# Gathers sixteen ahead and transposes a step sooner in a software pipeline of 32 steps

## The chip, the cores and the metric

The kernel runs on one NeuronCore of a Trainium2 chip. The metric is the device time of one execution in microseconds (us). Five queues of instructions work side by side and meet only at semaphores: TensorE (PE, its weight loads PEld), VectorE (DVE), ScalarE (ACT), GpSimd (POOL) and SyncE (SP), which here issues DMAs. GpSimd issues the indirect DMAs that gather rows of the tables.

## The reference, cut to what matters

```python
e = jnp.stack([tbl_0[ids[:, 0]], ..., tbl_31[ids[:, 31]]], axis=1)   # 2048 x 32 fields x 16
x0 = xk = e
for W in (W0, W1, W2):                                                # hk = 32, then 64, 64
    xk = relu(einsum('bmd,bhd,mhk->bkd', x0, xk, W))                  # k = 64
    outs.append(sum(xk, axis=2))
z = concatenate(outs, axis=1)
h = concatenate([z, dense_ctx], axis=1)
h = relu(h @ W_top1 + b_top1); h = relu(h @ W_top2 + b_top2)
y = h @ W_top3
```

Three layers form, for every sample and every one of the 16 embedding dimensions, all products of a field of x0 with a row of xk, and sum them with weights. A small network of three matrix products follows.

## The kernel before, in words

The batch is cut into 16 tiles of 128 samples, and each tile into two steps (the even and the odd embedding dimensions), so there are 32 steps of 1024 columns. Tile i feeds steps 2i and 2i+1. Tiles are counted from 0 here, so tile 8 is the ninth.

**What one step costs.** DVE forms products (`product`, line 429) of a stationary operand in PSUM (`tr`, the partner rows, for layer 0; `x_ps` and `s_ps` for layers 1 and 2) with rows of x0 in SBUF (`rep_a`, `rep_b`), and writes each into one of four slots (`slot`). PE multiplies each slot with weights into a bank `acc` (line 505). A step has 2 products for layer 0, 7 for layer 1 and 6 for layer 2, 15 in all. GpSimd makes a few products itself (`pool_prod`, line 386: two tiles for layer 1 in one instruction, four for layer 2 in another), and issues 16 gathers (line 365). ACT turns `acc` into the operands of the next layer (`x_sb`, line 657; the copy with swapped halves `s_sb`, line 669; into PSUM `x_ps`, line 678, and `s_ps`, line 685).

**The order of a step s.** PE runs layer 1 of step s, layer 0 of step s+1, layer 2 of step s-1. DVE makes the products in the same order, with the sums `z01` (line 439) in even steps from 2 on and `z2` (line 446) in every fourth step from 5 on (5, 9, 13, ...). So the layer-0 products of step s+1, which read `tr`, are made in step s.

**The turning of a tile.** Before the layer-0 products of step 2i can be made, this chain has to run:
1. GpSimd gathers the 32 fields of tile i into `emb` (two buffers, each free again once the tile two before has been transposed). In step s it issues the 16 gathers of half tile s+4, after the products for layer 2 of step s and for layer 1 of step s+1.
2. PE transposes `emb` into `tr` (`transpose`, line 491, 8 instructions). `TURN_IN_SECOND` sets where: in step 2i-2, in layer 2, ahead of its slot 2 (slot 5 for i = 2). Tile 1 is turned in step 1, in layer 1, ahead of slot 0 (`TURN_IN_FIRST`).
3. ACT copies `tr` to `x0t` (`take_x0t`, line 615).
4. SP stores it to DRAM (`store_rows`, lines 233 and 236, five DMAs a step), and, in `turned_rows`, waits until it has landed, loads `rep_a` of step 2i (line 250), loads `partner` of step 2i in 16 DMAs (`load_partner`, line 265), and stores the other half for step 2i+1. `partner` of step 2i+1 is loaded in the next step, once `partner` has been read.
5. ACT copies `partner` to `tr` (`show_partner`, line 630) and squares 32 of its rows (line 642), and DVE can go.

`rep_b` (line 255) of step s+1 is loaded in step s, once the four x products of layer 2 are made. SP issues in program order, as every engine does, so a wait in SP's queue holds back every DMA behind it. DRAM holds the rows of four steps; `rep_a` has three buffers, `rep_b` two, `partner` and `x0t` one.

Of the kernel before, what the change touches and what calls it, by code (L numbers as in the profile page):

```python
# [11 lines left out]
B, M, D, H = 2048, 32, 16, 64  # L12
NLAYER = 3
TILES = B // P
STEPS = 2 * TILES
# [18 lines left out]
         1: (("x", 0, 2), ("x", 2, 2), ("x", 4, 2), ("x", 6, 2), ("s", 2, 2), ("s", 4, 2), ("s", 6, 2)),  # L34
         2: (("x", 0, 2), ("x", 2, 2), ("x", 4, 2), ("x", 6, 2), ("s", 0, 2), ("s", 2, 2))}
X_SLOTS = 4
TURN_IN_FIRST = {1: (1, 0)}
TURN_IN_SECOND = {s: (s // 2 + 1, 5 if s == 2 else 2) for s in range(2, STEPS - 2, 2)}
IDS = 4
F1, F2 = 512, 256  # L40
NB = B // CH
# [10 lines left out]
def x_slots_end(layer, s):  # L52
    return FIRST_SLOT[layer, s] + X_SLOTS
# [4 lines left out]


def turned(s):  # L60
    return 1 + sum(at <= s for at in TURN_IN_FIRST) + sum(at < s for at in TURN_IN_SECOND)


def row_field(r):
# [5 lines left out]
                       for lo, hi, shift in ((0, g, 0), (g, P // QUAD, 1)) if lo < hi)  # L70
SINGLE_BLOCKS = tuple((g, i, i + 1, int(i >= g)) for g in range(P // QUAD) for i in range(QUAD // FB))
PATTERN_COPIES = 3 * (P // QUAD) - 1
SECOND_TILE_LEAD = 28


def partner_row(p):
# [5 lines left out]
def cin(nc, dense_t, ids, tables, w_top1, b_top1, w_top2, b_top2, w_top3, w0_pair, w0_swap,  # L82
        w0_own, w1, w2, rows_dram, z_dram, out):
    ctx = ExitStack()
    with ctx:
# [128 lines left out]
        def _(sp):  # L214
# [51 lines left out]
                                 .rearrange("p c n -> p (c n)"), partner_rows(s, lo, hi, shift))\  # L266
                        .then_inc(partner_in, 16)

            def turned_rows(i):

                store_rows(2 * i)
                sp.wait_ge(rows_stored[0], 16 * ROWS_DMAS * (i + 1))
                for g in range(len(GROUPS)):
                    load_a(2 * i, g)
                load_partner(2 * i)
                store_rows(2 * i + 1)

            def store_z01(i):
# [32 lines left out]
            for s in range(1, STEPS - 1):  # L311
                if s in TURN_IN_FIRST:
                    turned_rows(TURN_IN_FIRST[s][0])
                if s % 2 == 1 and s + 2 < STEPS:
                    load_partner(s + 2)
                if s % 2 == 0:
                    store_z01(s // 2 - 1)
                if s % 4 == 1 and s >= 5:
                    store_z2((s - 5) // 4)
                sp.wait_ge(slot_full, x_slots_end(2, s - 1))  # L320
                sp.wait_ge(pool_full[2], s)
                load_b(s + 1)
                if s in TURN_IN_SECOND:
                    turned_rows(TURN_IN_SECOND[s][0])
                elif s % 2 == 1 and s + 2 < STEPS:
                    for g in range(len(GROUPS)):
                        load_a(s + 2, g)
                if s % 2 == 0 and s // 2 - 1 + IDS < TILES:
                    load_ids(s // 2 - 1 + IDS)

            sp.wait_ge(slot_full, slots_end(2, STEPS - 3))
            sp.dma_start(z_all[H:H + D, 1, :], dense_t).then_inc(mlp_in, 16)
# [20 lines left out]
        @block.gpsimd  # L353
        def _(pool):
            def gather(i, ms):

                pool.wait_ge(ids_in[i % IDS], 16 * (i // IDS + 1))
                if i >= 2:
                    pool.wait_ge(transposed, i - 1)
                if i == 2:  # L360
                    pool.wait_ge(rows_spread, M // FB + 1)
                    for h in range(2):
                        pool.wait_ge(partner_spread[h], PATTERN_COPIES)
                for m in ms:
                    nc.gpsimd.indirect_dma_start(  # L365
                        emb[i % 2][:, m, :], None, tables[m][:, :],
                        bass.IndirectOffsetOnAxis(ap=ids_sb[:, i % IDS, m:m + 1], axis=0),
                    ).then_inc(gathered[i % 2], 16)

            def gather_half(n):  # L370

                if n < 2 * TILES:
                    gather(n // 2, range(M // 2 * (n % 2), M // 2 * (n % 2 + 1)))

            def products(layer, s):

# [13 lines left out]

            nc.gpsimd.memset(ident[:, :], 0.0).then_inc(ident_made, 1)
            pool.wait_ge(ident_made, 1)
            nc.gpsimd.affine_select(out=ident[:, :], in_=ident[:, :], compare_op=ALU.not_equal, fill=1.0,
                                    base=0, pattern=[[-1, P]], channel_multiplier=1).then_inc(ident_made, 1)
            gather(0, range(M))
            gather(1, range(SECOND_TILE_LEAD))
            products(1, 0)
            gather(1, range(SECOND_TILE_LEAD, M))
            for s in range(STEPS):
                if s < 3:  # L400
                    products(1, s + 1)
                products(2, s)
                if s >= 3 and s + 1 < STEPS:
                    products(1, s + 1)
                gather_half(s + 4)

        @block.vector
        def _(dve):
# [73 lines left out]
        def _(pe):  # L482
# [84 lines left out]
            for s in range(STEPS + 1):  # L567
                if s < STEPS:
                    layer_of(1, s, TURN_IN_FIRST.get(s, (None, None)), s)
                if 1 <= s < STEPS - 1:  # L570
                    layer_of(0, s + 1)
                if s >= 1:
                    layer_of(2, s - 1, TURN_IN_SECOND.get(s, (None, None)), s + 1)

            pe.wait_ge(mlp_in, 16 * 3)
            pe.wait_ge(z_early_in, 32)
# [31 lines left out]
        def _(act):  # L608
# [122 lines left out]
            show_x(1, 1, (1, 0))  # L731
            show_s(1, 1, (1, 0))
            keep_x(2, 0)
            take_x0t(1)
            keep_s(2, 0)
            keep_relu01(1, 0)
            for s in range(1, STEPS + 1):
                if s >= 2:
                    keep_relu2(s - 2)
                if s + 1 < STEPS:  # L740
                    show_partner(s + 1)
                    square(s + 1)
# [82 lines left out]
```

## Time and profile before

| | |
|---|---|
| median of 3 runs | 1314.67 us (1314.54 to 1316.08) |
| profiled execution, its own time | 1318.52 us |
| its span, first to last instruction | 1316.7 us |
| mean granted TensorE clock | 0.974 of full speed |
| DVE busy | 1114.0 us, 85% |
| PE busy | 1168.5 us, 89% |
| GpSimd busy | 917.7 us, 70% |
| ACT busy | 842.7 us, 64% |
| DMA, mean over the span | 134 GB/s |

The page counts an engine as busy from the start of an instruction to its end. PE's matmuls are pipelined and their ends are modelled, so its share says little on its own. DVE's share is that of an engine that sits in a steady loop of 32 steps with a head and a tail in which it has nothing to do. The rows further down show where it pauses inside the loop.

### The profile page before, as it was taken

Reading aid. Unit: us, or ns where it says so; the run is one execution under the profiler, and the core shown is the slowest. Engines: PE = TensorE matmul, PEld = TensorE weight load, DVE = VectorE, ACT = ScalarE, POOL = GpSimd, SP = SyncE. Lnnn points to the kernel's source line nnn. Section 1 sums busy time; section 2 is a strip of 40 time slices with the busy share of each in tenths; the row PEclk is TensorE's granted clock in tenths of the full one; section 3 lists DMA queues with packets and bytes.
Section 4 is the critical chain, followed back from the end, with each engine's and each line's share of the span. In section 5 each row is a group of like instructions: output and inputs, shape, how many; then the busy total and the mean of one; then the engine's idle time right before and its main releaser. Section 6 shows DMA issues by size and latency. Waiting matters only on the chain. (4 is left out here: it accounts for less than half of the span.)

```text
span 1316.7 us, 14285 instructions
## 1 busy us (share of the span) xinstructions
PE 1168.5 (89%) x5056; PEld 371.3 (28%) x5056; DVE 1114.0 (85%) x521; ACT 842.7 (64%) x894; POOL 917.7 (70%) x582
## 2 busy tenths in 40 slices
PE   0577989999899989999998999989999999999998
PEld 0322222323222222323222222323222222322343
DVE  0376979999899989999899989999899989999810
ACT  0556757686767657686766757686767667687432
POOL 7767887787777777887777787777777777544200
PEclk9988989999999999999899999999899989999999
DMA  2525263543525363544524363543525263533100
GB/s 48 163 83 162 96 197 134 181 152 133 188 77 165 108 198 133 182 152 138 191 75 148 119 197 133 182 152 130 197 74 165 105 197 133 180 148 104 39 6 1
DMA packets 88496, 176.68 MB, mean 134 GB/s; under 512 B 20740, under 2 KB 67588, under 8 KB 72280
## 3 DMA queue, kind: packets, MB, share of 16 engines
q1 hardware_dynamic: 72040, 171.53, 37.3%
q0 software_dynamic: 16384, 4.23, 3.8%
q8 instruction: 40, 0.66, 0.2%
q14 instruction: 32, 0.26, 0.1%
HBM read 156.28 MB, written 19.41 MB: 133 GB/s over the span
## 5 line engine op out<-in xcount | busy, mean ns | idle before, releaser
L505 PE MATMUL acc<-slot,w_sb 128*64 128x512 f32 x3840 | 889.0, 608 | 48.3 <-DVE slot L429 47.4
L365 POOL DMA_INDIRECT emb<-in_tbl,ids_sb x512 | 484.7, 947 | 152.5 <-issue 147.7
L505 PEld LDWEIGHTS acc<-slot,w_sb 128*64 128x64 f32 x3840 | 264.3, 139 | 659.4 <-issue 443.1
L386 POOL TENSOR_TENSOR pool_prod<-s_sb,rep_b 128x4096 f32<-128x4096 f32 x32 | 286.6, 8957 | 139.3 <-ACT s_sb L669 71.5
L429 DVE TENSOR_TENSOR slot<-x_ps,rep_a 128x2048 f32<-128x2048 f32 x128 | 286.7, 2280 | 29.3 <-ACT x_ps L678 25.8
L429 DVE TENSOR_TENSOR slot<-x_ps,rep_b 128x2048 f32<-128x2048 f32 x128 | 286.5, 2279 | 0.0
L669 ACT ACTIVATE s_sb<-x_sb 32x1024 f32<-32x1024 f32 x256 | 270.1, 1055 | 15.5 <-issue 11.4
L429 DVE TENSOR_TENSOR slot<-s_ps,rep_a 128x2048 f32<-128x2048 f32 x98 | 220.7, 2279 | 9.2 <-PE acc L505 4.8
L505 PE MATMUL acc<-pool_prod,w_sb 128*64 128x512 f32 x768 | 179.5, 603 | 13.7 <-POOL pool_prod L386 8.7
L429 DVE TENSOR_TENSOR slot<-tr,rep_a 128x2048 f32<-128x2048 f32 x62 | 139.0, 2283 | 58.0 <-issue 32.6
L657 ACT ACTIVATE x_sb<-acc 64x512 f32<-64x512 f32 x256 | 151.4, 591 | 26.2 <-PE acc L505 22.8
L386 POOL TENSOR_TENSOR pool_prod<-s_sb,rep_a 128x2048 f32<-128x2048 f32 x32 | 146.7, 4585 | 27.7 <-issue 27.6
L429 DVE TENSOR_TENSOR slot<-s_ps,rep_b 128x2048 f32<-128x2048 f32 x64 | 143.2, 2278 | 0.0
L693 ACT ACTIVATE relu<-x_sb 64x1024 f32<-64x1024 f32 x64 | 127.2, 1988 | 18.3 <-DVE z L439 17.5
L630 ACT ACTIVATE tr<-partner 128x1024 f32<-128x1024 f32 x30 | 32.1, 1069 | 150.1 <-DMA partner<-rows_dram 150.1
L685 ACT ACTIVATE s_ps<-s_sb 128x1024 f32<-128x1024 f32 x64 | 69.0, 1078 | 72.9 <-DVE slot L429 72.9
L505 PEld LDWEIGHTS acc<-pool_prod,w_sb 128*64 128x64 f32 x768 | 55.1, 139 | 128.0 <-issue 108.7
L678 ACT ACTIVATE x_ps<-x_sb 128x1024 f32<-128x1024 f32 x64 | 65.5, 1023 | 31.9 <-DVE slot L429 31.1
L709 ACT ACTIVATE relu<-acc 64x512 f32<-64x512 f32 x64 | 67.9, 1060 | 25.0 <-PE acc L505 24.3
L505 PE MATMUL acc<-squares,w_own_sb 32*64 32x512 f32 x124 | 39.0, 706 | 35.2 <-ACT squares L642 34.4
L491 PE MATMUL tr<-ident,emb 128*64 128x128 f32 x128 | 18.3, 288 | 45.6 <-DMA emb<-in_tbl,ids_sb 45.6
L615 ACT ACTIVATE x0t<-tr 64x1024 f32<-64x1024 f32 x16 | 16.3, 1020 | 49.3 <-PE tr L491 49.3
(61 smaller groups left out, 242.3 us busy)
## 6 DMA issues: line engine op xcount, KB each, us to landing
rep_b<-rows_dram SPq DMA_DIRECT2D x64, 1024.0 KB, 6.6
rep_a<-rows_dram SPq DMA_DIRECT2D x62, 1024.0 KB, 7.2
rows_dram<-x0t SPq DMA_DIRECT2D x128, 128.0 KB
partner<-rows_dram SPq DMA_DIRECT2D x480, 32.0 KB
emb<-in_tbl,ids_sb POOLq DMA_INDIRECT x512
w_sb<-in_W SPq DMA_DIRECT2D x2, 512.0 KB
rows_dram<-x0t SPq DMA_DIRECT2D x32, 32.0 KB
z_dram<-z SPq DMA_DIRECT2D x16, 64.0 KB
```

The source lines that it names most:

```text
L365: nc.gpsimd.indirect_dma_start(emb[i % 2][:, m, :], None, tables[m][:, :], bass.IndirectOffsetOnAxis(ap=ids_sb[:, i % IDS, m:m + 1], axis= ...
L386: nc.gpsimd.tensor_tensor(pool_prod[layer][:, :, :, :], s_sb[layer][:, :, :].unsqueeze(2).broadcast_to([P, 2, n, CH]), rep_tiles(s, t, n), ...
L429: nc.vector.tensor_tensor(slots[n % NSLOT][:, :, 0:width, :], x[:, :, :].unsqueeze(2).broadcast_to([P, 2, width, CH]), rep_tiles(s, t, wid ...
L491: last = nc.tensor.transpose(tr[0:H, half, P * j:P * (j + 1)], of[:, P * j + half:P * (j + 1):2], ident[:, :])
L505: last = nc.tensor.matmul(bank[H * c:H * c + H, :], weight, moving[:, c, :], start=start, stop=stop)
L630: nc.scalar.activation(partner_ps[s][:, :, :], partner[:, :, :], ACT.Copy).then_inc(partner_shown, 1)
L657: last = nc.scalar.activation(x_sb[layer][H * half:H * half + H, c, :], bank[H * c:H * c + H, :], ACT.Relu)
L669: last = nc.scalar.activation(s_sb[layer][QUAD * quad:QUAD * (quad + 1), :, :], x_sb[layer][of:of + QUAD, :, :], ACT.Copy)
L678: nc.scalar.activation(x_ps[:, :, :], x_sb[layer][:, :, :], ACT.Copy).then_inc(x_ready[layer], 1)
L685: nc.scalar.activation(s_ps[:, :, :], s_sb[layer][:, :, :], ACT.Copy).then_inc(s_ready[layer], 1)
L693: nc.scalar.activation(relu01[H * layer:H * layer + H, :, d:d + 2 * DC].rearrange("k b d -> k d b"), x_sb[layer + 1][0:H, :, :].rearrange( ...
L709: last = nc.scalar.activation(relu2[H * half:H * half + H, :, d:d + DC].rearrange("k b d -> k d b"), bank[H * c:H * c + H, :].rearrange("k ...
```

## The change

The same instructions run on the same data; only places in the queues differ.

- **Gathers.** `gathers_issued(s)` replaces `gather_half(s + 4)`. GpSimd issues 16 gathers in each of steps 0 to 3, 18 in each of steps 4 to 11, and 16 from step 12 on, so that by the end of step 11 it stands sixteen gathers (half a tile) ahead of where it stood.
- **Start.** GpSimd makes its first product after 20 gathers of the second tile, where it made it after 28 (`SECOND_TILE_LEAD`). Tile 1 is turned ahead of slot 2 of layer 1, not slot 0, and ACT takes its `x0t` after `keep_s(2, 0)` and `keep_relu01(1, 0)`.
- **Tiles 2 to 7.** They are turned in the same step as before, in layer 2, ahead of slot 5 (tile 2, as before), 3, 1, 0, 0, 0, where it was slot 2 for tiles 3 to 7. For the three at slot 0 ACT takes `x0t` ahead of `keep_x(1, s + 1)`, and SP stores the rows before it waits for and issues the load of `rep_b`, and loads `partner` ahead of `rep_a`.
- **Tiles 8 to 15.** They are turned in step 2i-3 (13, 15, ..., 27), ahead of slot 5 of layer 2, not in step 2i-2 ahead of slot 2. SP stores both halves in that step, and from step 13 on loads `partner` and `rep_a` of step s+2 in every step s, also the even ones.
- **Ids.** SP loads those of a tile at the end of an odd step, one step sooner.

```diff
-TURN_IN_FIRST = {1: (1, 0)}
-TURN_IN_SECOND = {s: (s // 2 + 1, 5 if s == 2 else 2) for s in range(2, STEPS - 2, 2)}
+TURN_IN_FIRST = {1: (1, 2)}
+TURN_SLOT = {2: 5, 4: 3, 6: 1}
+TURN_IN_SECOND = {s: (s // 2 + 1, TURN_SLOT.get(s, 0)) for s in range(2, 13, 2)}
+TURN_A_STEP_AHEAD = {s: ((s + 3) // 2, 5) for s in range(13, STEPS - 4, 2)}
+AHEAD = 16
...
+def gathers_issued(s):
+    return min(M * TILES, M // 2 * (s + 5) + min(AHEAD, max(0, 2 * (s - 3))))
...
-SECOND_TILE_LEAD = 28
+SECOND_TILE_LEAD = 20
...
-            def turned_rows(i):
+            def turned_rows(i, ahead_of_b=None):
                 store_rows(2 * i)
+                if ahead_of_b is not None:
+                    sp.wait_ge(slot_full, x_slots_end(2, ahead_of_b - 2))
+                    sp.wait_ge(pool_full[2], ahead_of_b - 1)
+                    load_b(ahead_of_b)
                 sp.wait_ge(rows_stored[0], 16 * ROWS_DMAS * (i + 1))
+                if ahead_of_b is not None:
+                    load_partner(2 * i)
                 for g in range(len(GROUPS)):
                     load_a(2 * i, g)
-                load_partner(2 * i)
+                if ahead_of_b is None:
+                    load_partner(2 * i)
                 store_rows(2 * i + 1)
...
-                if s % 2 == 1 and s + 2 < STEPS:
+                if (s % 2 == 1 or s > max(TURN_IN_SECOND)) and s + 2 < STEPS:
                     load_partner(s + 2)
...
-                sp.wait_ge(slot_full, x_slots_end(2, s - 1))
-                sp.wait_ge(pool_full[2], s)
-                load_b(s + 1)
-                if s in TURN_IN_SECOND:
-                    turned_rows(TURN_IN_SECOND[s][0])
-                elif s % 2 == 1 and s + 2 < STEPS:
+                if TURN_IN_SECOND.get(s, (0, 1))[1] == 0:
+                    turned_rows(TURN_IN_SECOND[s][0], s + 1)
+                else:
+                    sp.wait_ge(slot_full, x_slots_end(2, s - 1))
+                    sp.wait_ge(pool_full[2], s)
+                    load_b(s + 1)
+                    if s in TURN_IN_SECOND:
+                        turned_rows(TURN_IN_SECOND[s][0])
+                if (s % 2 == 1 or s > max(TURN_IN_SECOND)) and s + 2 < STEPS:
                     for g in range(len(GROUPS)):
                         load_a(s + 2, g)
-                if s % 2 == 0 and s // 2 - 1 + IDS < TILES:
-                    load_ids(s // 2 - 1 + IDS)
+                if s in TURN_A_STEP_AHEAD:
+                    for half in range(2):
+                        store_rows(2 * TURN_A_STEP_AHEAD[s][0] + half)
+                if s % 2 == 1 and s // 2 + IDS < TILES:
+                    load_ids(s // 2 + IDS)
...
-            def gather_half(n):
-                if n < 2 * TILES:
-                    gather(n // 2, range(M // 2 * (n % 2), M // 2 * (n % 2 + 1)))
+            def gathers(lo, hi):
+                for i in range(lo // M, (hi + M - 1) // M):
+                    gather(i, range(max(lo - M * i, 0), min(hi - M * i, M)))
...
-                gather_half(s + 4)
+                gathers(gathers_issued(s - 1), gathers_issued(s))
...
             keep_x(2, 0)
-            take_x0t(1)
             keep_s(2, 0)
             keep_relu01(1, 0)
+            take_x0t(1)
...
+                if TURN_IN_SECOND.get(s, (0, 1))[1] == 0:
+                    take_x0t(TURN_IN_SECOND[s][0])
                 if s + 1 < STEPS:
                     keep_x(1, s + 1)
-                    if s in TURN_IN_SECOND and s > 2:
+                    if s in (4, 6):
                         take_x0t(TURN_IN_SECOND[s][0])
                         show_x(1, s + 1, (2, s - 1))
                         keep_s(1, s + 1)
...
+                if s in TURN_A_STEP_AHEAD:
+                    take_x0t(TURN_A_STEP_AHEAD[s][0])
                 if s < STEPS:
                     keep_relu01(1, s)
```

PE, the transposes of tile 8 (`L491`/`L512`, which read `emb0`). Before they stand in layer 2 (weights `w2_sb`) of step 14, two slots in:

```order
L505 MATMUL acc0<-pool_prod2,w2_sb 64x512 x8
L505 MATMUL acc0<-slot3,w2_sb 64x512 x4
L505 MATMUL acc0<-slot0,w2_sb 64x512 x4
L491 MATMUL tr<-ident,emb0 64x128 x8
L505 MATMUL acc0<-slot1,w2_sb 64x512 x4
L505 MATMUL acc0<-slot2,w2_sb 64x512 x4
```

Now they stand one slot before the end of layer 2 of step 13, with layer 1 of the next step behind them:

```order
L526 MATMUL acc1<-slot3,w2_sb 64x512 x4
L526 MATMUL acc1<-slot0,w2_sb 64x512 x4
L512 MATMUL tr<-ident,emb0 64x128 x8
L526 MATMUL acc1<-slot1,w2_sb 64x512 x4
L526 MATMUL acc0<-slot2,w1_sb 64x512 x4
L526 MATMUL acc0<-slot3,w1_sb 64x512 x4
```

They moved up by 15 rows, past 12 slots.

SP's queue over steps 13 and 14, before (from the load of `rep_b` for step 14 on; the first stores of `x0t` are those of step 16):

```order
L255 DMA rep_b0<-rows_dram 128x2048 x2
L250 DMA rep_a0<-rows_dram 128x2048 x2
L281 DMA z_dram<-z01 128x128
L255 DMA rep_b1<-rows_dram 128x2048 x2
L233 DMA rows_dram<-x0t 64x4x128 x4
L236 DMA rows_dram<-x0t 64x128
L250 DMA rep_a1<-rows_dram 128x2048 x2
L265 DMA partner<-rows_dram 8x1024 x16
L233 DMA rows_dram<-x0t 64x4x128 x4
L236 DMA rows_dram<-x0t 64x128
```

SP's queue over the same two steps now:

```order
L263 DMA rep_b0<-rows_dram 128x2048 x2
L258 DMA rep_a0<-rows_dram 128x2048 x2
L241 DMA rows_dram<-x0t 64x4x128 x4
L244 DMA rows_dram<-x0t 64x128
L241 DMA rows_dram<-x0t 64x4x128 x4
L244 DMA rows_dram<-x0t 64x128
L227 DMA ids_sb<-in_ids 128x32
L273 DMA partner<-rows_dram 8x1024 x16
L296 DMA z_dram<-z01 128x128
L263 DMA rep_b1<-rows_dram 128x2048 x2
L258 DMA rep_a1<-rows_dram 128x2048 x2
```

The ten stores of tile 8 stand in step 13, and the `partner` and `rep_a` of step 16 in step 14, `partner` ahead of that step's `rep_b`.

GpSimd's queue at the start, before and then now (60 and 52 gathers ahead of the first product):

```order
L365 DMA emb<-in_tbl,ids_sb 128x16 x60
L386 TENSOR_TENSOR pool_prod<-s_sb,rep_a 128x2048
L365 DMA emb<-in_tbl,ids_sb 128x16 x4
L386 TENSOR_TENSOR pool_prod<-s_sb,rep_a 128x2048
L386 TENSOR_TENSOR pool_prod<-s_sb,rep_b 128x4096
L365 DMA emb<-in_tbl,ids_sb 128x16 x16
```

```order
L386 DMA emb<-in_tbl,ids_sb 128x16 x52
L407 TENSOR_TENSOR pool_prod<-s_sb,rep_a 128x2048
L386 DMA emb<-in_tbl,ids_sb 128x16 x12
L407 TENSOR_TENSOR pool_prod<-s_sb,rep_a 128x2048
L407 TENSOR_TENSOR pool_prod<-s_sb,rep_b 128x4096
L386 DMA emb<-in_tbl,ids_sb 128x16 x16
```

Eight gathers moved behind the first product.

## Rows read from the trace of the kernel before

**Rows 1.** Page, part 1: engine, busy us (share of the span), xinstructions.
```profile
PE 1168.5 (89%) x5056; PEld 371.3 (28%) x5056; DVE 1114.0 (85%) x521; ACT 842.7 (64%) x894; POOL 917.7 (70%) x582
```

**Rows 2.** Groups of instructions on DVE, 630 to 1172 us: busy, mean ns | idle before.
```profile
L429 DVE TENSOR_TENSOR slot<-x_ps,rep_a 128x2048 f32<-128x2048 f32 x60 | 134.4, 2281 | 10.2 <-ACT x_ps L678 6.9 <-PE acc L505 3.3
...
L429 DVE TENSOR_TENSOR slot<-s_ps,rep_a 128x2048 f32<-128x2048 f32 x44 | 99.1, 2279 | 2.3 <-PE acc L505 2.3
L429 DVE TENSOR_TENSOR slot<-tr,rep_a 128x2048 f32<-128x2048 f32 x30 | 67.2, 2282 | 22.5 <-issue 19.7 <-PE acc L505 2.8
```

**Rows 3.** Waits of DVE, 336 to 582 us: waited for, us in total, times, longest.
```profile
DVE slot L429 <- issue: 12.2, 4, 5.4
DVE slot L429 <- ACT x_ps L678: 5.3, 4, 1.6
DVE slot L429 <- PE acc L505: 0.9, 1, 0.9
```

**Rows 4.** Windows, two pairs: us, PE, PEld, DVE, ACT, POOL busy (x), PEclk, DMA, GB/s.
```profile
559.30:633.50 74.20, 68.57 (x310) 20.98 (x306) 68.31 (x31) 51.20 (x54) 58.28 (x38) 1.00 0.46 149
633.50:708.40 74.90, 70.19 (x304) 21.39 (x304) 70.61 (x33) 51.22 (x54) 58.02 (x37) 0.95 0.44 147
```

**Rows 5.** Timeline, DVE: start, us, engine, line, operation [idle before <-releaser].
```profile
87.94 4.49 DVE L429 TENSOR_TENSOR slot<-x_ps,rep_a 128x2048 f32<-128x2048 f32 x2 [7.24 <-ACT x_ps L678]
...
113.80 4.49 DVE L429 TENSOR_TENSOR slot<-tr,rep_a 128x2048 f32<-128x2048 f32 x2 [10.38 <-ACT tr L630]
...
263.22 4.49 DVE L429 TENSOR_TENSOR slot<-tr,rep_a 128x2048 f32<-128x2048 f32 x2 [0.64 <-issue]
...
338.20 4.49 DVE L429 TENSOR_TENSOR slot<-tr,rep_a 128x2048 f32<-128x2048 f32 x2 [5.05 <-issue]
...
357.38 4.49 DVE L429 TENSOR_TENSOR slot<-x_ps,rep_a 128x2048 f32<-128x2048 f32 x2 [1.51 <-ACT x_ps L678]
...
609.39 4.48 DVE L429 TENSOR_TENSOR slot<-s_ps,rep_a 128x2048 f32<-128x2048 f32 x2
```

**Rows 6.** Timeline, tile 8 on PE, ACT and SP's queue, 602 to 635 us.
```profile
602.69 3.60 PE L505 MATMUL acc<-pool_prod,w_sb 128*64 128x512 f32 x16
...
605.03 2.40 ACT L657 ACTIVATE x_sb<-acc 64x512 f32<-64x512 f32 x4
...
609.66 1.09 PE L491 MATMUL tr<-ident,emb 128*64 128x128 f32 x8
...
610.79 1.02 ACT L615 ACTIVATE x0t<-tr 64x1024 f32<-64x1024 f32 x1 [3.35 <-PE tr L491]
...
611.89 2.98 SPq L233 DMA_DIRECT2D rows_dram<-x0t  x4
...
619.99 0.80 SPq L250 DMA_DIRECT2D rep_a<-rows_dram  x2
...
620.91 5.63 SPq L265 DMA_DIRECT2D partner<-rows_dram  x16
...
632.42 1.03 ACT L630 ACTIVATE tr<-partner 128x1024 f32<-128x1024 f32 x1 [10.19 <-DMA partner<-rows_dram]
...
634.57 1.97 PE L505 MATMUL acc<-squares,w_own_sb 32*64 32x512 f32 x4 [3.06 <-ACT squares L642]
```

**Rows 7.** Timeline, POOL, the end of one step and the next.
```profile
603.37 0.94 POOL L365 DMA_INDIRECT emb<-in_tbl,ids_sb  x1 [0.30 <-issue]
606.48 8.96 POOL L386 TENSOR_TENSOR pool_prod<-s_sb,rep_b 128x4096 f32<-128x4096 f32 x1 [2.17 <-PE acc L505]
617.27 4.58 POOL L386 TENSOR_TENSOR pool_prod<-s_sb,rep_a 128x2048 f32<-128x2048 f32 x1 [1.83 <-issue]
```

**Rows 8.** DMA issues: KB each, median us from issue to landing.
```profile
rep_b<-rows_dram SPq DMA_DIRECT2D x64, 1024.0 KB, 6.6
```

**Rows 9.** Timeline, POOL and ACT at the start.
```profile
77.93 4.53 POOL L386 TENSOR_TENSOR pool_prod<-s_sb,rep_a 128x2048 f32<-128x2048 f32 x1
...
82.54 4.25 ACT L669 ACTIVATE s_sb<-x_sb 32x1024 f32<-32x1024 f32 x4 [11.41 <-issue]
...
94.83 1.02 ACT L615 ACTIVATE x0t<-tr 64x1024 f32<-64x1024 f32 x1
```

More of the change, by code:

```diff
@@ L60, in turned @@
 def turned(s):
-    return 1 + sum(at <= s for at in TURN_IN_FIRST) + sum(at < s for at in TURN_IN_SECOND)
+    return 1 + sum(at <= s for at in TURN_IN_FIRST) + sum(at < s for at in (*TURN_IN_SECOND, *TURN_A_STEP_AHEAD))
+def gathers_issued(s):
+    return min(M * TILES, M // 2 * (s + 5) + min(AHEAD, max(0, 2 * (s - 3))))
 def row_field(r):
@@ L572, in _ @@
                 if s >= 1:
-                    layer_of(2, s - 1, TURN_IN_SECOND.get(s, (None, None)), s + 1)
+                    layer_of(2, s - 1, {**TURN_IN_SECOND, **TURN_A_STEP_AHEAD}.get(s, (None, None)), s + 1)
             pe.wait_ge(mlp_in, 16 * 3)
```

## The prediction

> **What bounds the kernel now.** I read the page's busy shares first [rows 1]: PE 89% and DVE 85% both look full. The windows over two pairs of steps (one tile each) decide between them [rows 4]. DVE is busy 68.31 us of 74.20 in a pair without `z2` and 70.61 of 74.90 in one with it, so it pauses 5.9 and 4.3 us. Its product lasts 2.28 us and starts every 2.2, so 30 products, `z01` and half a `z2` are 69.5 us a pair: that is the floor of a pair for DVE. PE shows 68.6 to 70.2 us in the same windows, but its matmuls are pipelined and their ends modelled; 16 of them in 3.60 us [rows 6] are 0.22 us each, and 300 of them 66 us. ACT has 51 us, GpSimd is busy 58 us. DVE is thus the bound while it works, and what a change can give is DVE's pauses.
>
> Where these lie is in the groups of DVE's products for steps 16 to 30 [rows 2]: 22.5 us before `slot<-tr` (layer 0), 10.2 before `slot<-x_ps` and 2.3 before `slot<-s_ps`, 35.0 in all. In the stretch before, 336 to 582 us (steps 8 to 14), the waits add up to 12.2 + 5.3 + 0.9 = 18.4 us [rows 3], two of them, 5.05 us before `tr` and its echo of 1.51 before `x_ps`, for step 8 [rows 5].
>
> **The pause before `tr` is the chain of the turned tile.** For tile 8 [rows 6]: transposes at 609.66, `x0t` 610.79 to 611.81, stores from 611.89, `rep_a` at 619.99, 16 `partner` DMAs from 620.91, `partner` in `tr` from 632.42. From the start of `x0t` to a DVE that can go it is 22.7 us. DVE passes the end of its x products at 609.39 [rows 5] and has 2 products left there and 7 of layer 1, 9 x 2.2 = 19.8, so it wants `tr` at 629.2 and gets it 4.3 us later. The 10.2 and 2.3 us further on are its echo: ACT stood 10.19 us at `partner` [rows 6] and then has everything of the step still to do in a row, so the next `x_ps` is late, and PE stood 3.06 us and lags.
>
> **Tiles 8 to 15.** The transposes move past 12 slots, 12 x 2.2 = 26 us of DVE's time, while the pause is 4.3 us for tile 8 and 22.5 / 8 = 2.8 us on average. Nothing of the chain is then late: `partner` of step 2i is loaded in step 2i-2, right after `partner` of step 2i-1 has been read, as odd steps do it today, and those never pause. The echo goes with it, if ACT keeps up by itself. In a step without an echo ACT starts `x_sb` at 605.03 [rows 6]; 2.40 for it, 4.25 for `s_sb` [rows 9], 1.03 for `x_ps` end at 612.7, and DVE needs it at 609.39 + 4.4 = 613.8. This cover is 1.1 us thin, but it holds. The moved `x0t` (1.02 us) stands behind that `x_ps`, ahead of `relu01` and `s_ps`, which DVE wants 8.8 us after `x_ps`: hidden. PE does the 8 transposes (1.09 us) in either place. **Term: -35.0.**
>
> **The clock.** One of the two pairs shows a granted clock of 0.95, the other 1.00 [rows 4], and four matmuls of `squares` after an idle 3.06 us take 1.97 us [rows 6], where PE starts at the lower of its two levels, 1.2 GHz. Without the pauses I take 1.00 throughout. The Trainium skill (TensorE: Matmul & The Clock Gate, section "What's actually happening") says that the array is throttled unless recent activity releases it; by that rule the 2.3 us of PE echo go together with the idle time, and if they stayed in spite of it, the term would be -32.7.
>
> **Tiles 5 to 7 (steps 10 to 14).** They are turned in slot 0. PE starts that layer at 602.69 [rows 6], so the transposes end near 603.9. ACT is free for `x0t` when `s_sb` ends, just before 605.03: `x0t` is ready at 606.1, not 611.8. The five stores take 3.2 us and end at 609.3, as `rep_b` is released at 609.4; `partner` goes out near 611 to 613 and not at 620.91, and `rep_a` behind it near 617 to 619, before the 619.99 of today. The chain gains 6 us or more against waits of 5.4 us at most [rows 3]. Priced at its cover: `x0t` delays `x_sb` and `x_ps` on ACT by 1.02, to 613.7 against 613.8. **Term: 18.4 - 5.05 - 1.5 (echo of step 8) = -11.9.**
>
> **Tiles 3 and 4.** Tile 3 is turned one slot later. A slot is 1.8 us on PE, and `x_ps` stands behind `x0t` on ACT, so DVE waits about 1 us there and the pause of 0.64 us [rows 5] grows by the rest: **+1.8**. Tile 4 is turned one slot sooner: its 5.05 us [rows 5] shrink by a slot: **-1.8**. Tile 2 is turned where it was and keeps its pause.
>
> **Start.** GpSimd's first product begins at 77.93 because 28 gathers of 1.25 us (0.94 and a gap of 0.30 [rows 7]) stand ahead of it. ACT waits for it until 82.54 to overwrite `s_sb` [rows 9], and DVE for ACT: 7.24 us before 87.94 [rows 5]. Eight gathers fewer move it to 67.9, its end to 72.5: the 7.24 go, and DVE starts layer 1 of step 1 at 80.7. But the pause after it, 10.38 us before 113.80 [rows 5], hangs on tile 1. Its last gather still ends near 87.3; PE reaches slot 2 and transposes near 89; ACT, which now does `x_sb`, `s_sb` and `relu01` first from 82.8 on (2.4 + 4.3 + 2.0), takes `x0t` at 91.5 where it was 94.83 [rows 9]. So only 3.3 us of the 7.24 arrive; the other 4 wait again at `tr`. **Term: -3.2**, the rest is unchanged up to tile 3.
>
> **GpSimd, which pays.** Its step is 8.96 + 4.58 [rows 7] + 16 x 1.25 = 33.5 us, with 18 gathers 36.0. DVE's step without pauses is 32.9, or 35.1 with a sum, 34.7 on average. Over steps 4 to 11 GpSimd falls behind DVE; step by step, with the pauses that I leave at steps 5 to 8, it is 6.6 us late at step 12, and from then on gains 1.2 us a step. What it may be late: the layer-1 product ends 13.5 us after the start of the layer-2 one at 606.48 and PE wants it at 624.5, 18.0 after: 4.5 us; beyond that PE waits, and DVE can fill four slots before it feels it, which makes 7.6 us in all. Gathers: tile 8 is complete 13.5 + 20 + about 1 us for the landing, 34.5 us, after the layer-2 product of step 12 has started. PE starts that layer of the next step 34.7 - 3.8 = 30.9 us after it (602.69 against 606.48 [rows 6, 7]) and reaches slot 5 some 13.5 us later, at 44.4: 9.9 us of room. Tile 5 is complete with the tenth gather of step 7, at 27, and is turned at 30.9: 3.9 us, with a lag of 1.3 by then. Tiles 6 and 7 have more. The waits GpSimd has now, 2.17 and 1.83 us [rows 7], are for PE and for an `s_sb` that stands behind `x0t` on ACT; both are absorbed or gone. **Term: 0**, with 1 us of room at the tightest; 10 us if its waits stay.
>
> **Sum.** -35.0 - 11.9 + 1.8 - 1.8 - 3.2 = -50.1 us. On the profiled execution's own 1318.52 that is 1268.4; it lies 3.9 us above the median, so on 1314.67 it is 1264.6. I say **1265 us**, own range 1258 to 1272.
>
> **Rivals.**
> 1. *ACT becomes the bound.* Its cover of 1.1 us is consumed by `x0t` or by semaphores, and the 1.5 us echo stays in most steps. Some 22 steps from 9 to 30 at 0.7 to 1.4 us give back 15 to 30: about 1287 at the middle. For it: the margin of 0.1 us in steps 8, 10, 12. Against: even steps do the same work today without a pause. 10%.
> 2. *GpSimd stays behind.* Its lag passes 7.6 us in steps 10 to 13 and PE and DVE wait for it: 5 to 12 us, 1270 to 1277. 10%.
> 3. *`rep_b` is late.* In steps 8, 10, 12 the stores stand ahead of it in SP's queue. `rep_b` issued at 609.5 lands 6.6 us later [rows 8], at 616.1 to 617; DVE wants it from 618.2. A late `x0t` delays it one for one: up to 2 us x 3, 1270. 4%.
> 4. *Slower: GpSimd sets the pace.* Its waits of 4 us a pair stay and the extra gathers come on top. A step with 18 gathers is then 36.0 + 3.4 = 39.4 against today's 37.0, 19 us over eight steps, and transposes that wait for gathers hold PE in mid-layer, so the later steps keep today's length: 1314.7 - 3.2 + 19 = 1330. The point at which it decides is a GpSimd step of 37.0 us. Against it: these waits are for PE and ACT, which come sooner. 4%.
> 5. *The move does nothing*, since the pause before `tr` has another cause (`rep_a`, say): 1311. Against it: `partner` is what ACT waits for [rows 6]. 2%.
> 6. *More goes than I count*: tile 2's pause as well, 1257 or less. 5%.
>
> That leaves 65% for the forecast. The range for 8 in 10 takes in rivals 2 and 3 and the lower part of rival 1, and below it most of what could still go: **1256 to 1284**. About 0.2% (2.6 us) is what a measurement can tell from no change. Faster 94%, same 2%, slower 4%.
>
> **What would show it.** Right: no idle time before `slot<-tr` from step 16 on and none before `slot<-x_ps`; ACT does not wait for `partner`; a pair of 68.3 to 70.6 us; clock 1.00; the first product of layer 1 of step 1 near 81 us, `tr` of step 2 near 110.6. GpSimd's idle before its products goes to zero over steps 6 to 16 and comes back later. Wrong: idle on DVE put down to ACT `x_ps` in every step (rival 1), to `pool_prod` or `emb` on PE (rivals 2 and 4), to `rep_b` (rival 3).

## The result, and the profile after

| | before | changed |
|---|---|---|
| median of the timed runs | 1315.38 us (4 runs) | 1265.54 us (1264.69 to 1266.23, 4 runs) |
| profiled execution, its span | 1316.7 us | 1264.4 us (own time 1266.23) |
| mean granted TensorE clock | 0.974 | 0.988 |

The ratio is 0.962, with a 95% interval of 0.9603 to 0.9637: 49.8 us faster, where 50.1 were forecast.

The page's busy shares, against [rows 1]:

```profile
PE 1149.1 (91%) x5056; PEld 368.8 (29%) x5056; DVE 1112.1 (88%) x521; ACT 842.8 (67%) x894; POOL 916.9 (73%) x582
```

DVE does the same work (1112.1 us) in a shorter span. The steady loop, groups of DVE's products between 600 and 1120 us (busy, mean ns | idle before), against [rows 2]:

```profile
L450 DVE TENSOR_TENSOR slot<-x_ps,rep_a 128x2048 f32<-128x2048 f32 x62 | 138.8, 2279 | 0.0
...
L450 DVE TENSOR_TENSOR slot<-s_ps,rep_a 128x2048 f32<-128x2048 f32 x45 | 101.3, 2279 | 0.0
L450 DVE TENSOR_TENSOR slot<-tr,rep_a 128x2048 f32<-128x2048 f32 x30 | 67.1, 2279 | 0.0
```

The 22.5, 10.2 and 2.3 us of idle time are 0.0, and the waits of DVE in this stretch are an empty list. ACT does not wait for `partner` there; before it did so eight times between 630 and 1172 us, for 78.9 us. Two pairs of steps, from `slot<-tr` to `slot<-tr`, the same steps as in [rows 4] (us, busy of PE, PEld, DVE, ACT, POOL with counts, clock, DMA, GB/s):

```profile
545.55:613.68 68.13, 66.05 (x302) 21.13 (x304) 68.13 (x33) 51.05 (x53) 58.33 (x38) 1.00 0.51 168
613.68:684.00 70.32, 67.68 (x308) 20.96 (x304) 70.32 (x33) 51.17 (x53) 59.91 (x40) 1.00 0.48 157
```

DVE is busy for all of 68.13 and 70.32 us, which were 74.20 and 74.90, and the granted clock is 1.00 in both. The pair with 0.95 held one long wait of PE, the 3.06 us before `squares` [rows 6]; in the two pairs here PE's longest wait is 1.0 us. That agrees with the rule that the forecast takes from the Trainium skill (TensorE: Matmul & The Clock Gate, "What's actually happening"): the 0.95 went with the long wait.

What is left of the pauses up to the last `tr` lies before 400 us. DVE's timeline (start, us, operation [idle before <-releaser]), to set beside [rows 5]:

```profile
110.90 4.49 DVE L450 TENSOR_TENSOR slot<-tr,rep_a 128x2048 f32<-128x2048 f32 x2 [15.37 <-ACT tr L651]
...
188.11 4.49 DVE L450 TENSOR_TENSOR slot<-tr,rep_a 128x2048 f32<-128x2048 f32 x2 [7.49 <-ACT tr L651]
...
243.36 4.49 DVE L450 TENSOR_TENSOR slot<-x_ps,rep_a 128x2048 f32<-128x2048 f32 x2 [0.82 <-ACT x_ps L699]
...
334.80 4.49 DVE L450 TENSOR_TENSOR slot<-tr,rep_a 128x2048 f32<-128x2048 f32 x2 [4.71 <-issue]
```

Step 2 still waits 15.37 us for `tr`, step 4 waits 7.49, step 8 waits 4.71. The pause of step 6 (0.64 before) is gone; 0.82 us before `x_ps` stand in its place, from `x0t` ahead of it on ACT. Added up over the loop, DVE's pauses from 65 us to the last `tr` fall from 83.1 to 33.8 us, 49.3 less. The two profiled spans differ by more, 52.3 us: DVE is also busy for 1.9 us less (1112.1 against 1114.0), and the loop is 0.9 us sooner at its first `x_ps` product. The medians differ by 49.8, since the profiled execution before took 1318.52 us, 3 us more than its median.

GpSimd pays as forecast. Its layer-2 products of steps 11, 12, 13, 16 and 17:

```profile
490.71 8.97 POOL L407 TENSOR_TENSOR pool_prod<-s_sb,rep_b 128x4096 f32<-128x4096 f32 x1
...
526.58 8.97 POOL L407 TENSOR_TENSOR pool_prod<-s_sb,rep_b 128x4096 f32<-128x4096 f32 x1
...
559.97 8.94 POOL L407 TENSOR_TENSOR pool_prod<-s_sb,rep_b 128x4096 f32<-128x4096 f32 x1
...
660.08 8.98 POOL L407 TENSOR_TENSOR pool_prod<-s_sb,rep_b 128x4096 f32<-128x4096 f32 x1
...
694.28 8.96 POOL L407 TENSOR_TENSOR pool_prod<-s_sb,rep_b 128x4096 f32<-128x4096 f32 x1 [0.84 <-PE acc L526]
```

With 18 gathers a step takes 526.58 - 490.71 = 35.9 us, with 16 of them 33.4. It has no idle time before these products from step 8 to step 16, and the first wait for PE is back at step 17. At step 12 PE has used up the last products at about 521.6, so GpSimd is 5.0 us late there (6.6 forecast). PE waits for it, 0.58 us at 504.25 and 1.28 us at 540.12, and once for a gather:

```profile
559.00 0.94 POOL L386 DMA_INDIRECT emb<-in_tbl,ids_sb  x1 [0.30 <-issue]
...
565.25 1.09 PE L512 MATMUL tr<-ident,emb 128*64 128x128 f32 x8 [1.01 <-DMA emb<-in_tbl,ids_sb]
```

The first line is the issue of tile 8's last gather, and PE can transpose only 6.2 us after it. DVE feels none of the three waits.

### The profile page after: what moved, and what is told of

It reads as the page before. It is cut to its first block, busy times and chain, and to the rows that moved or that the text cites. A ratio compares the mean times of both kernels' runs of the same rounds, so it can differ in the third digit from the quotient of the medians.

```text
span 1264.4 us, 14278 instructions
## 1 busy us (share of the span) xinstructions
PE 1149.1 (91%) x5056; PEld 368.8 (29%) x5056; DVE 1112.1 (88%) x521; ACT 842.8 (67%) x894; POOL 916.9 (73%) x582
## 4 chain that ended last, share of the span: by engine, by line
DVE 26%; PE 20%; issue 14%; DMA 9%; ACT 3%; SPq 1%; POOL 1%; DVEq 0%; ACTq 0%
DVE slot L450 24%; PE acc L526 15%; DMA rep_b<-rows_dram 9%; DVE z L460 1%; ACT relu L714 1%; PE s_ps L617 1%; DVE z L467 1%; ACT x_sb L678 1%; ACT s_sb L690 1%; PE tr L512 1%; PE x_ps L617 1%; PE tr L617 1%; PE tr L607 0%; PE x_ps L609 0%; PE x_ps L607 0%
## 5 line engine op out<-in xcount | busy, mean ns | idle before, releaser
L526 PE MATMUL acc<-slot,w_sb 128*64 128x512 f32 x3840 | 877.5, 602 | 37.9 <-DVE slot L450 36.9
L526 PE MATMUL acc<-pool_prod,w_sb 128*64 128x512 f32 x768 | 175.9, 593 | 4.2 <-POOL pool_prod L407 4.2
L730 ACT ACTIVATE relu<-acc 64x512 f32<-64x512 f32 x64 | 67.9, 1061 | 35.9 <-PE acc L526 35.3
L512 PE MATMUL tr<-ident,emb 128*64 128x128 f32 x128 | 18.3, 288 | 49.1 <-DMA emb<-in_tbl,ids_sb 49.1
L526 PE MATMUL acc<-squares,w_own_sb 32*64 32x512 f32 x124 | 36.0, 657 | 18.8 <-ACT squares L663 18.3
```

The lines of the kernel that those rows point to most:

```text
L526: last = nc.tensor.matmul(bank[H * c:H * c + H, :], weight, moving[:, c, :], start=start, stop=stop)
L730: last = nc.scalar.activation(relu2[H * half:H * half + H, :, d:d + DC].rearrange("k b d -> k d b"), bank[H * c:H * c + H, :].rearrange("k ...
```

## The experiments

All ran beside the kernel before; its medians in the three series were 1316.5, 1316.6 and 1316.5 us.

**The gathers are not issued ahead.**

```diff
-AHEAD = 16
+AHEAD = 0
```

> The changed kernel, but GpSimd issues 16 gathers in every step, none ahead. Theory (the gathers ahead are what lets the transposes move): tile 8 is complete 34.5 us after the layer-2 product of step 13 has started, where PE reaches slot 5 of that step some 9.7 us after it. PE stands about 25 us in each of the steps 13, 15, ..., 27, DVE fills four slots (8.8 us) and then stands about 16 us: 8 x 16 = 130 us, 1395 us, slower than before the change. In steps 8, 10 and 12 PE stands 4 us at slot 0. Rival (the step sooner alone does it, since gathers run early enough anyway): 1266 us and no wait of PE for emb.

Measured: 1492.6 us, ratio 1.134 (1.130 to 1.138). One tile in the timeline (PE, DVE, POOL):

```profile
583.02 2.29 DVE L450 TENSOR_TENSOR slot<-x_ps,rep_b 128x2048 f32<-128x2048 f32 x1
...
605.94 1.92 PE L512 MATMUL tr<-ident,emb 128*64 128x128 f32 x8 [26.21 <-DMA emb<-in_tbl,ids_sb]
...
607.79 10.04 PE L526 MATMUL acc<-slot,w_sb 128*64 128x512 f32 x40
...
611.02 2.29 DVE L450 TENSOR_TENSOR slot<-x_ps,rep_b 128x2048 f32<-128x2048 f32 x1 [25.71 <-PE acc L526]
...
632.90 8.97 POOL L407 TENSOR_TENSOR pool_prod<-s_sb,rep_b 128x4096 f32<-128x4096 f32 x1 [28.32 <-PE acc L526]
```

The direction and PE's wait (26.2 us; 25 expected) are the theory's. Its size was 100 us off. I had taken the four slots as a cushion of 8.8 us for DVE, but DVE waits 25.7 us, as long as PE. The rows show where the cushion goes. PE stops at 579.73, and DVE fills free slots until 585.31, 5.6 us longer. PE goes on at 605.94, but DVE can go on only at 611.02, 5.1 us later: PE has the 8 transposes to do and then a whole slot to read, at a granted clock of 0.50 to 0.61, before a slot is free. What DVE gains at the stop it loses at the restart. GpSimd then waits 28.3 us for PE, so that both are in one ring: gathers, transposes, PE's use of `pool_prod`, GpSimd's next products, gathers.

**Tiles 8 to 15 not a step sooner, but as tiles 5 to 7.**

```diff
-TURN_IN_SECOND = {... for s in range(2, 13, 2)}
-TURN_A_STEP_AHEAD = {s: ((s + 3) // 2, 5) for s in range(13, STEPS - 4, 2)}
+TURN_IN_SECOND = {... for s in range(2, STEPS - 2, 2)}
+TURN_A_STEP_AHEAD = {}
```

> The changed kernel, but tiles 8 to 15 are turned like tiles 5 to 7: in step 2i-2, slot 0 of layer 2, stores ahead of rep_b, partner ahead of rep_a. Theory (the chain was 0.5 to 4.4 us late, and slot 0 brings it 6 us sooner, so the whole step is more than is needed): 1265 to 1268 us, no pause before tr. Rival (the whole step is what removes the pauses of tiles 8 to 15): most of the 35.0 us come back, 1290 to 1300 us.

Measured: 1265.75 us, ratio 0.9619 (0.9594 to 0.9643), and no pause on DVE from 356 us to the tail. The theory holds. The step sooner, which stands in the change's name, adds nothing to slot 0 with its new order on SP.

**Tiles 3 to 7 turned as before.**

```diff
-TURN_SLOT = {2: 5, 4: 3, 6: 1}
+TURN_SLOT = {2: 5, 4: 2, 6: 2, 8: 2, 10: 2, 12: 2}
...
-                    if s in (4, 6):
+                    if s in (4, 6, 8, 10, 12):
```

> The changed kernel, but tiles 3 to 7 are turned ahead of slot 2, with SP's and ACT's old order for them. Theory: the 11.9 us of tiles 5 to 7 come back, 1277 us. Rival (these tiles' pauses are hidden by the gathers ahead or by the lag of GpSimd): within 3 us of 1265.5 us.

Measured: 1279.55 us, ratio 0.9719 (0.9693 to 0.9745), 14.0 above the changed kernel. In its trace 13.2 us of pauses stand at tiles 5 to 7, where the kernel before had 11.9, and 8.9 us at tiles 3 and 4, 1.2 more than in the changed kernel.

**The start alone, on the kernel before.** The edit is the three lines of the start (`TURN_IN_FIRST`, `SECOND_TILE_LEAD`, the place of `take_x0t(1)`).

> The kernel before with the change at the start alone: first product of GpSimd after 20 gathers of the second tile, tile 1 turned ahead of slot 2, x0t after s_sb and relu01. Theory: -3 us, 1312 us; the 7.24 us before 87.94 us go and the pause before tr of step 2 grows from 10.4 to about 15. Rival (the 7.24 us arrive in full): 1308 us.

Measured: 1315.90 us against 1316.47, ratio 1.0001 (0.9985 to 1.0017). The one trace of it has the forecast's start:

```profile
110.10 4.49 DVE L429 TENSOR_TENSOR slot<-tr,rep_a 128x2048 f32<-128x2048 f32 x2 [14.71 <-ACT tr L630]
...
187.14 4.49 DVE L429 TENSOR_TENSOR slot<-tr,rep_a 128x2048 f32<-128x2048 f32 x2 [7.33 <-ACT tr L630]
```

`tr` of step 2 comes 3.7 us sooner than in [rows 5], after a pause of 14.71. Its span, 1313.6 us, is still 3.1 us below the profiled one before, but that one was 2 to 4 us above the medians of its kernel. In the timed runs no gain is left; where it goes was not found.

**The changed kernel with the old start**, and the changed kernel once more beside it.

> The changed kernel with the old start (28 gathers before GpSimd's first product, tile 1 turned ahead of slot 0, x0t taken first). Theory (the start is worth its 3 us only in the first steps, as the start alone on the old kernel gave 1315.9 against 1316.5): 0 to 3 us above the changed kernel run beside it. Rival (it frees GpSimd for the gathers ahead and is needed): 6 us or more above it.

> The changed kernel, unaltered, on the same chip as the others of this call: 1265.5 us within 0.2% by every theory.

Measured: 1268.23 us, ratio 0.9636 (0.9623 to 0.9649), against 1266.02 us, ratio 0.9619 (0.9606 to 0.9633). The start is worth 2.2 us here by the medians; the five times of each overlap (1266.8 to 1269.0 against 1265.5 to 1267.8), so its size is not settled between 0 and some 4. It is not what carries the gathers.

**Half the gathers ahead, and no step sooner.** As the second experiment, and

```diff
-    return min(M * TILES, M // 2 * (s + 5) + min(AHEAD, max(0, 2 * (s - 3))))
+    return min(M * TILES, M // 2 * (s + 5) + min(AHEAD, max(0, s - 3)))      # AHEAD = 8
```

> Half the gathers ahead (8, one more in each of steps 4 to 11) and tiles 5 to 15 all turned in step 2i-2 at slot 0. Theory (a step sooner is more than is needed, slot 0 needs the tile complete only some 4 us sooner than 16 gathers a step give; GpSimd with 17 gathers costs 34.7 us, DVE's own step, so it does not fall behind, and the 4.7 us before tr of step 8, which hang on a gather of tile 4, shrink): no pause from step 10 on, 1262 to 1265 us. Rival (sixteen ahead are needed): PE waits for emb at slot 0 and the time is above 1270 us.

Measured: 1265.66 us, ratio 0.9616 (0.9603 to 0.9629). Eight ahead do as well as sixteen. The pause before `tr` of step 8 did not shrink (5.22 us), so it does not hang on a gather of tile 4; the experiment after the next shows on what.

**Slot 0 without any gather ahead.** As the second experiment, with `AHEAD = 0`.

> Tiles 5 to 15 turned in step 2i-2 at slot 0 and no gathers ahead: the move without its payment. A tile is complete 34.5 us after the layer-2 product of step 2i-3 and PE comes to slot 0 some 31 us after it, so PE stands 3 to 4 us for emb, once a pair. Theory (as the first run of the series showed, DVE stands as long as PE does, four slots are no cushion, and SP's stores hold back rep_b as well): 3 to 5 us x 11 tiles, about 1300 to 1315 us. Rival (the four slots hide 4 us): 1266 us.

Measured: 1330.1 us, ratio 1.0104 (1.0083 to 1.0125): 13.6 us slower than before the change, and 15 us above the upper end expected. One tile (PE, POOL, DVE):

```profile
684.02 1.90 PE L512 MATMUL tr<-ident,emb 128*64 128x128 f32 x8 [5.02 <-issue]
...
685.84 4.98 PE L526 MATMUL acc<-pool_prod,w_sb 128*64 128x512 f32 x16
...
691.01 8.95 POOL L407 TENSOR_TENSOR pool_prod<-s_sb,rep_b 128x4096 f32<-128x4096 f32 x1 [8.50 <-PE acc L526]
...
692.59 4.49 DVE L450 TENSOR_TENSOR slot<-s_ps,rep_a 128x2048 f32<-128x2048 f32 x2 [6.99 <-PE acc L526]
```

PE waits 5.02 us for the gathers, the last of which GpSimd issued at 681.57, and then does the 8 transposes at a granted clock of 0.50 (1.90 us against 1.09) and the 16 matmuls behind them in 4.98 us against 3.65. The wait and these 2.1 us make up the 6.99 that DVE waits; GpSimd waits 8.50 for PE. DVE waits for PE 12 times, 65.4 us in all. A pair is 75 us long, where it was 74. This is the slower rival of the forecast, at a lower point: it needs no GpSimd step of 37 us, only transposes that come ahead of the gathers.

**The stores behind the load of `rep_b`.** As the second experiment, and in `turned_rows`

```diff
-                store_rows(2 * i)
                 if ahead_of_b is not None:
                     sp.wait_ge(slot_full, x_slots_end(2, ahead_of_b - 2))
                     sp.wait_ge(pool_full[2], ahead_of_b - 1)
                     load_b(ahead_of_b)
+                store_rows(2 * i)
```

> The kernel of e2 (tiles 5 to 15 turned at slot 0 of step 2i-2), with one thing undone: SP issues and waits for rep_b before the stores of x0t, as the old kernel did. Theory (it is the order against rep_b that makes the stores land late: 4.3 and 5.8 us after their last issue behind rep_b, 1.6 us ahead of it): the stores land some 10.5 us after rep_b's release whatever the slot, partner goes out near 619 in the frame of tile 8 and not 611, is ready 12 to 13 us after and DVE pauses 0 to 3 us a tile plus the echo: 1275 to 1290 us. Rival (slot 0 alone makes the chain early enough): 1266 us.

Measured: 1287.69 us, ratio 0.9793 (0.9773 to 0.9812), 22 us above the second experiment. SP's queue for tile 8, and DVE's waits from 630 to 1172 us (us in total, times, longest):

```profile
597.63 0.79 SPq L263 DMA_DIRECT2D rep_b<-rows_dram  x2
...
598.66 2.74 SPq L241 DMA_DIRECT2D rows_dram<-x0t  x4
...
601.44 0.84 SPq L244 DMA_DIRECT2D rows_dram<-x0t  x1
...
608.25 5.36 SPq L273 DMA_DIRECT2D partner<-rows_dram  x16
```

```profile
DVE slot L450 <- DMA rep_a<-rows_dram: 13.9, 10, 2.6
```

The last store is issued by 602.28 and has landed only at 608.25, 6.0 us later, with the 2 MB of `rep_b` ahead of it. The second of those two loads was issued at 598.0 and landed 8.5 us later, at 606.5, so the stores follow it by 1.8 us. `rep_a` then comes too late for `tr`'s products. Compare the changed kernel, tile 6 (stores ahead of `rep_b`):

```profile
448.83 1.09 PE L512 MATMUL tr<-ident,emb 128*64 128x128 f32 x8
...
451.07 1.02 ACT L636 ACTIVATE x0t<-tr 64x1024 f32<-64x1024 f32 x1
...
452.18 2.61 SPq L241 DMA_DIRECT2D rows_dram<-x0t  x4
...
454.83 0.61 SPq L244 DMA_DIRECT2D rows_dram<-x0t  x1
...
455.55 1.01 SPq L263 DMA_DIRECT2D rep_b<-rows_dram  x2
...
457.22 5.85 SPq L273 DMA_DIRECT2D partner<-rows_dram  x16
```

Last store issued by 455.44, landed before 457.22. The Trainium skill (DMA: Bandwidth & Descriptors, "Queues, rings and completion order") says that the increment of a DMA's semaphore lands only after every earlier write of the same DMA engine. By that rule a small store behind a large load cannot signal before the load has landed. The trace agrees: 6.0 us behind `rep_b`, 1.8 us or less ahead of it. Whether the stores' data or only their signal is late, these runs do not show.

**More work on ACT**, 2 x 1.06 us and 0.63 us a step from step 14 on, of which nothing is used.

```diff
+                if s >= 14:
+                    for n in range(k * (s - 14), k * (s - 13)):       # k = 2 (1024 wide) or 1 (512 wide)
+                        if n:
+                            act.wait_ge(spared, n)
+                        nc.scalar.activation(spare[:, :, :], ident..., ACT.Copy).then_inc(spared, 1)
                 if s + 1 < STEPS:
                     keep_x(1, s + 1)
```

> The changed kernel with two more copies of 128x1024 on ACT (about 1.0 us each, into a spare tile) in each of steps 14 to 32, after s_sb of layer 2 and ahead of x_sb of layer 1. Their output is used by nothing. Theory (ACT's cover for the next x_ps is 1.1 us): 2.1 to 2.3 us more leave 1.0 to 1.2 us of pause before x_ps in each of 17 steps, 17 to 20 us, about 1284 us. Rival (the pause comes back in full, since PE's later start adds to it): 35 us or more, 1300 us. Rival (ACT has 8 us of room): 1266 us.

> The same with one copy of 128x512 (about 0.6 us) in each of steps 14 to 32. Theory: under the cover of 1.1 us, so 1265 to 1267 us and no pause before x_ps. Rival (ACT is already the bound): 0.6 us x 17 = 10 us, 1276 us.

Measured: 1288.88 us, ratio 0.9789 (0.977 to 0.9808), with DVE's waits

```profile
DVE slot L452 <- ACT x_ps L701: 20.5, 16, 1.5
```

and 1265.32 us, ratio 0.9616 (0.9597 to 0.9634), with none. 0.63 us hide, and of 2.11 us about 1.3 show in each of 16 steps (20.5 us) and a little at the tail. ACT's cover is thus some 0.8 us a step, not 1.1: rival 1 of the forecast was under one instruction away.

**A version from these runs.** Six gathers ahead from step 0 on, every tile from 3 on at slot 0 of step 2i-2, tile 2 at slot 1, all with the stores ahead of `rep_b`.

```diff
-TURN_SLOT = {2: 5, 4: 3, 6: 1}
-TURN_IN_SECOND = {... for s in range(2, 13, 2)}
-TURN_A_STEP_AHEAD = {s: ((s + 3) // 2, 5) for s in range(13, STEPS - 4, 2)}
-AHEAD = 16
+TURN_SLOT = {2: 1}
+TURN_IN_SECOND = {... for s in range(2, STEPS - 2, 2)}
+TURN_A_STEP_AHEAD = {}
+AHEAD = 6
...
-    return min(M * TILES, M // 2 * (s + 5) + min(AHEAD, max(0, 2 * (s - 3))))
+    return min(M * TILES, M // 2 * (s + 5) + (AHEAD if s >= 0 else 0))
...
-                if TURN_IN_SECOND.get(s, (0, 1))[1] == 0:
+                if s in TURN_IN_SECOND:
                     turned_rows(TURN_IN_SECOND[s][0], s + 1)       # the same test ahead of take_x0t
```

> A version from what the runs showed: six gathers ahead from step 0 on (GpSimd stands idle 8.5 us there, so they cost nothing) and 16 in every step after; tile 2 turned ahead of slot 1, tiles 3 to 15 ahead of slot 0, all in step 2i-2, all with stores ahead of rep_b and partner ahead of rep_a. Theory: tile 2 is complete 7.5 us sooner, the 7.5 us before tr of step 4 and the 4.7 before that of step 8 go with their echoes of 1.4 each, at a cost of 1 to 2 us: 1252 to 1257 us. Rival (the slow steps at the start are bound by ACT and PE): 1262 us or more.

Measured: 1254.62 us, ratio 0.9534 (0.952 to 0.9547), 10.9 us below the changed kernel; DVE's pauses from 65 us to the last `tr` are 22.8 us, 11.0 less. The gathers fit in where GpSimd stood idle in the changed kernel (its layer-1 product of step 2):

```profile
91.71 8.87 POOL L407 TENSOR_TENSOR pool_prod<-s_sb,rep_b 128x4096 f32<-128x4096 f32 x1
...
128.97 4.56 POOL L407 TENSOR_TENSOR pool_prod<-s_sb,rep_a 128x2048 f32<-128x2048 f32 x1 [8.53 <-issue]
```

DVE's pauses after 100 us that are over 1.2 us, up to the tail:

```profile
111.23 4.49 DVE L448 TENSOR_TENSOR slot<-tr,rep_a 128x2048 f32<-128x2048 f32 x2 [15.31 <-ACT tr L649]
...
169.52 4.49 DVE L448 TENSOR_TENSOR slot<-x_ps,rep_a 128x2048 f32<-128x2048 f32 x2 [3.96 <-PE acc L524]
...
235.50 4.49 DVE L448 TENSOR_TENSOR slot<-s_ps,rep_a 128x2048 f32<-128x2048 f32 x2 [2.16 <-PE acc L524]
```

The 7.49 and 4.71 us are gone, as expected; two waits in steps 3 and 4 cost 6 us, more than the 1 to 2 expected. The second follows PE, which stood 2.07 us ahead of tile 3's transposes, whose last gather was issued at 226.72. In the first, ACT is as late as PE:

```profile
160.76 1.02 ACT L634 ACTIVATE x0t<-tr 64x1024 f32<-64x1024 f32 x1 [4.06 <-PE tr L510]
...
168.39 1.03 ACT L697 ACTIVATE x_ps<-x_sb 128x1024 f32<-128x1024 f32 x1
```

ACT waits 4.06 us for tile 2's transposes at slot 1, and `x_ps`, which stands behind `x0t`, ends at 169.42, 0.10 us before DVE goes on.

## Why the prediction was right, and where not

- **DVE is the bound and the gain is its pauses**: shown. 83.1 us of them became 33.8, 49.3 less, and the medians fell by 49.8. That the sum lies within 0.3 us of this is partly luck: terms below missed in both directions, and the median before moved between 1314.7 and 1316.6 us from series to series.
- **Tiles 8 to 15, -35.0**: 0.0 us are left. The move by 26 us does remove pauses of 4.3, but it is more than is needed: slot 0 gives the same time (e2).
- **Tiles 5 to 7, -11.9**: the 11.85 us are gone, and 0.26 are new (see the rivals). For tile 5:

```profile
380.40 1.02 ACT L636 ACTIVATE x0t<-tr 64x1024 f32<-64x1024 f32 x1
...
384.75 4.47 DVE L450 TENSOR_TENSOR slot<-s_ps,rep_a 128x2048 f32<-128x2048 f32 x2
...
387.43 6.14 SPq L273 DMA_DIRECT2D partner<-rows_dram  x16
```

`partner` goes out 2.7 us after DVE passes 384.75, where it was 11.5 us after 609.39 [rows 5, 6]; the forecast had 2 to 4. Two things carry this, the slot and the order of the stores. Without the order 22 us come back (e9), of the 47 that the eleven tiles had lost; the other 25 are left to slot 0, together with `partner` ahead of `rep_a`, and these two were not tested apart.
- **Tiles 3 and 4, +1.8 and -1.8**: the terms that were mis-sized. Tile 3 measured -0.7: its later slot costs 0.8 us before `x_ps` as forecast, but `partner` is not later. Tile 4 measured -0.45. Its timeline, where stores follow `rep_b`:

```profile
308.79 1.09 PE L512 MATMUL tr<-ident,emb 128*64 128x128 f32 x8
...
309.92 1.02 ACT L636 ACTIVATE x0t<-tr 64x1024 f32<-64x1024 f32 x1 [1.64 <-PE tr L512]
310.24 4.47 DVE L450 TENSOR_TENSOR slot<-s_ps,rep_a 128x2048 f32<-128x2048 f32 x2
...
310.34 0.80 SPq L263 DMA_DIRECT2D rep_b<-rows_dram  x2
...
311.37 2.90 SPq L241 DMA_DIRECT2D rows_dram<-x0t  x4
...
314.31 0.88 SPq L244 DMA_DIRECT2D rows_dram<-x0t  x1
...
321.02 0.80 SPq L258 DMA_DIRECT2D rep_a<-rows_dram  x2
...
333.69 1.03 ACT L651 ACTIVATE tr<-partner 128x1024 f32<-128x1024 f32 x1 [12.30 <-DMA partner<-rows_dram]
```

`x0t` starts 0.3 us before DVE passes 310.24, where it started 1.4 us after 609.39 [rows 5, 6]: 1.7 us sooner. But the stores stand behind both loads of `rep_b`, and land at 321.02, 10.8 us after 310.24, where it was 10.6 us after 609.39. In both traces that is 1.7 us after the second load of `rep_b` has landed (8.6 us after its issue at 310.71; 8.4 after 609.86). The slot was gained and given back to `rep_b`. Together the two terms measured -1.1 where the forecast had 0.
- **Start, -3.2**: `tr` of step 2 came 2.9 us sooner in the trace, with a pause of 15.37; by `tr` of step 6 1.9 of them are left (261.35 against 263.22). In timed runs it is 0 (e4) and 2.2 us (e5).
- **GpSimd, 0**: the term was right and its lag near (5.0 us at step 12 where 6.6 were forecast), but both rooms beside it were wrong. The 7.6 us counted four slots as a cushion, and e1 and e8 show that DVE waits as long as PE does, or longer. The 9.9 us for tile 8's gathers were used up: PE reached slot 5 37.7 us after the layer-2 product of step 12, not 44.4, and the last gather took 6.2 us from its issue, not about 1, so PE waited 1.01 us. What kept the term at 0 is that PE's waits for GpSimd in the loop stayed at 0.6 to 1.3 us, and DVE did not feel them.
- **Rivals.** ACT (10%) was nearer than I had it, at 0.8 us. In a step with `x0t` at slot 0 nothing is left of that: in step 8 `x_ps` ends at 389.05 and DVE takes its next product at 389.15 without a pause, as the forecast's margin of 0.1 us had it. `rep_b` late, with the stores ahead of it, did occur, but once and for 0.26 us:

```profile
396.09 2.29 DVE L450 TENSOR_TENSOR slot<-x_ps,rep_b 128x2048 f32<-128x2048 f32 x1 [0.26 <-issue]
```

The second load of `rep_b` of that step was issued at 386.7 and landed 9.3 us later, at 396.0. The slower case exists (e1, e8), and it is the gathers ahead that keep it away.

## What to carry to other kernels

When a chain is late by a few microseconds, look at what it queues behind before moving it further: here slot 0 with five small stores ahead of two large loads did what a whole step did, and the order alone was 22 us of it. Work that is moved ahead of its inputs turns a hidden wait into a ring through two engines, so pay for the move first; half of what was paid here was enough. Free slots between two engines let the writer run on when the reader stops, here for 5.6 us, but the reader needs time to free the next one when it goes on, here 5.1 us: count both.

## What the runs showed of the hardware that I had not expected

- Five stores of 544 KB together have landed within 1.8 us of their last issue when nothing large is ahead of them. Behind 2 MB of loads they landed 4.3 to 6.0 us after it in three traces, each time 1.7 to 1.8 us after the last of those loads.
- Eight transposes take 1.09 us at a granted clock of 1.00, and 1.90 and 1.92 us at 0.50, where PE had stood 5.0 and 26 us before them.
- The last gather of tile 8 was issued at 559.00, while SP issued the 2 MB of `rep_b` (from 558.85 on), and PE could transpose 6.2 us later. In e8, where no load went out beside it, it was 2.4 us (681.57 to 684.02).
